# Layer 0: VectorE divides the attention output ahead of the feed-forward operations of the same slice

### What is the reference?

```python
xn = layernorm(x)
q, k, v = split_heads(xn @ Wq.T + bq), split_heads(xn @ Wk.T + bk), split_heads(xn @ Wv.T + bv)  # 16 heads of 8
attn = softmax(einsum('hbnd,hbmd->hbnm', k, q) / sqrt(128))          # no causal mask
s = merge_heads(einsum('hbnm,hbmd->hbnd', attn, v)) @ Wo.T + bo
h = silu(xn @ (w_gate / 127).T) * (xn @ (w_up / 127).T)              # 384 hidden
g = silu(h @ (w_down / 127).T)
x = x + s * g
```

### What does the change do?

In layer 0, the only layer without a causal mask, the call of the feed-forward's VectorE operations moves from ahead of the division to behind it in the same slice. The call does something in slices 1, 3, 5 and 7, the division in slices 1 and 2, so only slice 1 has another order: reciprocal and product of half 0 first, then the two feed-forward products. Nothing is added or taken away.

```diff
@@ VectorE's body of attention_layer, in each slice s
-                    if nxt is not None:
+                    if nxt is not None and causal:
                         F.vector(dve, nxt, q, s)
                     if s in (1, 2) and prev is not None:
...
                         dve.tensor_tensor(m.o[:, k, :].rearrange("p (h d) -> p h d", d=HD), heads[:, :, 0:HD],
                                           m.rsum[:, k, :].unsqueeze(2).broadcast_to([P, HEADS, HD]), ALU.mult)\
                            .then_inc(norm_dve.sem, 1)
+                    if nxt is not None and not causal:
+                        F.vector(dve, nxt, q, s)
                     if s == turn_new + 1 and new is not None and rope:
```

### Where does the old version spend its time?

How to read it: one execution, slowest core, us unless ns; L and a number is a source line. 1 busy time by engine, 2 the same in 40 slices (tenths; PEclk the granted TensorE clock), 3 DMA queues, 4 the chain that set the end, 5 groups by cost and what they waited for, 6 DMA issues and landing times. The chain is left out here.

```text
span 1956.9 us, 42808 instructions
## 1 busy us (share of the span) xinstructions
PE 1591.2 (81%) x12584; PEld 1115.3 (57%) x12585; DVE 1146.8 (59%) x3797; ACT 897.2 (46%) x2117; POOL 580.8 (30%) x830
## 2 busy tenths in 40 slices
PE   0788888885999959998997598788874958888887
PEld 0555555552344436776996366565553745666665
DVE  3667777753565525443443577877772237778784
ACT  0456666661344433333553365555541314555554
POOL 0011111101344335652222243544443012333331
PEclk9899999996999988998998698988896978999999
DMA  6423222217960000001222533333311423444542
GB/s 223 98 60 72 65 65 65 65 34 210 290 209 1 1 1 23 28 27 45 62 62 77 140 90 89 90 85 85 85 30 40 127 57 87 104 90 89 108 87 50
DMA packets 213918, 162.06 MB, mean 83 GB/s; under 512 B 21981, under 2 KB 196927, under 8 KB 213414
## 3 DMA queue, kind: packets, MB, share of 16 engines
q1 hardware_dynamic: 197360, 134.01, 26.7%
q0 software_dynamic: 10496, 19.31, 4.0%
q10 hardware_dynamic: 5942, 7.24, 1.1%
HBM read 69.11 MB, written 92.80 MB: 83 GB/s over the span
## 5 line engine op out<-in xcount | busy, mean ns | idle before, releaser
L472 ACT ACTIVATE prob<-T 128x384 f32<-128x384 f32 (+1 forms) x768 | 363.8, 525 | 125.8 <-PE T L291 89.7
L250 PE MATMUL S<-tri,ident_b 128*128 128x256 bf16 x512 | 150.3, 294 | 104.2 <-DMA stack<-parts_dram 60.4
L574 DVE TENSOR_REDUCE rowmax<-S 128x1 f32<-128x128 f32 x512 | 144.6, 282 | 127.9 <-PE S L269 125.0
L575 DVE TENSOR_REDUCE rowmax<-S 128x1 f32<-128x256 f32 x512 | 211.3, 413 | 0.0
L577 DVE TENSOR_REDUCE rowmax<-S 128x2 f32<-128x512 f32 x256 | 164.4, 684 | 54.9 <-PE S L273 54.9
L313 PE MATMUL O<-prob,vaug 128*32 128x256 f32 (+1 forms) x3072 | 188.5, 365 | 1.4 <-ACT prob L472 1.4
L694 POOL TENSOR_TENSOR X<-X,gated 128x256 f32<-128x256 f32 (+1 forms) x48 | 35.2, 734 | 430.9 <-DVE gated L635 429.7
L269 PE MATMUL S<-stack 65*128 65x256 bf16 x512 | 149.1, 291 | 0.0
L250 PE MATMUL T<-tri,ident_b 128*128 128x256 bf16 x512 | 147.0, 287 | 1.6 <-DMA stack<-shift 1.0
L289 PE MATMUL T<-stack 128*128 128x256 bf16 x512 | 146.0, 285 | 0.0
L460 ACT ACTIVATE oTn<-O 128x256 f32<-128x256 f32 x192 | 73.5, 383 | 148.1 <-PE O L313 146.3
(11 more groups left out here) (404 smaller groups left out, 3967.9 us busy)
## 6 DMA issues: line engine op xcount, KB each, us to landing
stack<-parts_dram SPq DMA_DIRECT2D x192, 192.0 KB, 4.1
parts_dram<-parts SPq DMA_DIRECT2D x96, 192.0 KB, 2.3
sparse_x<-zeros SPq DMA_DIRECT2D x1, 16896.0 KB, 61.8
sparse_y<-zeros SPq DMA_DIRECT2D x1, 16896.0 KB, 121.9
parts_dram<-parts SPq DMA_DIRECT2D x96, 128.0 KB, 1.9
parts_dram<-parts SPq DMA_DIRECT2D x96, 64.0 KB, 1.6
prob<-sparse_x SPq DMA_DIRECT2D x72, 64.0 KB, 1.8
sparse_y<-prob POOLq DMA_DIRECT2D x72, 64.0 KB, 1.8
```

The source lines that it names most:

```text
L250: pe.matmul(bank[:, 0:384].rearrange("p (a c) -> p a c", a=3)[:, 0:3:2, :], m.ident_b[:, :], m.tri2[:, tri, :, :], start=True, stop=False, ...
L472: act.activation(m.prob[:, h % PRING, 0:W], m.T[h % 2][:, 0:W], ACT.Exp, scale=scale)\
L574: dve.tensor_reduce(m.rowmax[:, 0, h:h + 1], S[:, 0:128], AX.X, ALU.max)
L575: r = dve.tensor_reduce(m.rowmax[:, 1, h:h + 1], S[:, 128:384], AX.X, ALU.max)
```

### How long did it take before?

| what | value |
|---|---|
| median of 3 runs | 1957.41 us |
| the runs | 1976.72, 1957.41, 1954.32 us |
| the profiled execution | 1959.36 us, span 1956.9 us |
| PE, DVE, ACT, POOL busy over the span | 81%, 59%, 46%, 30% |
| 240 to 340 us (layer 0): PE, DVE, ACT busy | 87.00, 71.86, 62.52 us of 100 |
| the same stretch: granted TensorE clock, DMA share | 0.98, 0.31 |

### What was expected?

The prediction took TensorE, busy 87% of layer 0's steady stretch, to set the pace. An earlier division would gain 14 x 0.88 = 12.3 us at most, 11 taken after small losses, giving 1946 us, range 1938 to 1956.

### Did it help?

Faster: a run takes 0.92% less time than it did.

| | before | after |
|---|---|---|
| median | 1958.8 us (7 runs, 1954.32 to 1976.72) | 1945.27 us (7 runs, 1938.65 to 1951.33) |
| ratio after/before, 95% interval | | 0.9908 [0.9881, 0.9935] |
| profiled span | 1956.9 us | 1944.7 us |
| last operation of layer 0 starts at | 447.85 us | 427.82 us |
| from there to the end of the span | 1509.1 us | 1516.9 us |

The kernel is faster by 13.5 us in the medians; the ratio itself stands for 18.0 us of 1958.8 and its interval for 12.7 to 23.3 us. In this pair of profiled executions layer 0 is 20.0 us shorter, and layers 1 to 3, whose order did not change, are 7.8 us longer. The experiments say how much of each is lasting.

The account below looks back on a forecast made before the run.

Parts of the forecast that it names:

- The wait on the path: Layer 0: TensorE's transposed row maxima wait 28.4 us in 14 turns for VectorE's division, with nothing else to do.
- The size of the step: Layer 0, each of 14 turns: the division and the transposed maxima behind it start 0.88 us earlier.
- the 11 that it kept of its 12.3 us: Layer 0: 14 x 0.88 us is 12.3 us gained at most, of which the forecast took 11.
- waits behind: Waits on VectorE's maxima, the exponentials and the shift transfers, expected to take a little of the 12.3 us gain.
- The feed-forward products 0.5 us later: VectorE, layer 0: the two products come 0.54 us later, but the next matmul needing them is slices away.
- the other case: The products' 0.54 us delay reaches TensorE, the earlier maxima only wait elsewhere: 7.6 us more, 1965 us; no own chance given.
- 12.3 us at most: Layer 0: the most the swap could gain, 0.88 us in each of 14 turns.

### Why was the prediction right, and where it was short?

The forecast was 1946 us in a range of 1938 to 1956; the kernel took 1945.27 us. The main cause of the gain is the one it named: the first half's division on VectorE releases bank M some 0.8 us earlier in each of 14 turns, so TensorE's transposed row maxima, which must wait for that bank, start earlier, and everything behind them in TensorE's order moves up.

- **The wait on the path.** The forecast took TensorE's wait for the division, 2.0 us in each of 14 turns, as time in which it has nothing else to do. Right: the wait fell from 28.4 to 16.9 us over 14 turns, 0.82 us each, and a turn at full clock from 23.39 to 22.61 us, 0.78 us. With two extra VectorE products of 0.75 us put ahead of the division, and the new order kept, the wait went back to 26.2 us over 14 turns, the turn to 23.3 to 23.4 us and the whole time to 0.9991 [0.996, 1.0022] of before. So it is the division's lateness that costs, and not the place of the feed-forward products.
- **The size of the step.** The forecast took 0.88 us a turn from one turn of the timeline. In that turn it was exactly right: the transposed maxima started 2.03 us behind VectorE's normalisation and now start 1.15 us behind it. But two kinds of turn alternate, and in the other kind the two feed-forward products held the division back by only 0.79 us, and the maxima start 0.79 us earlier. 14 turns make 11 to 12 us, close to the 11 that it kept of its 12.3 us. It meant the difference as something lost to waits behind; the turn shortened by as much as the wait, so no such loss is seen, and its one turn was the longer of the two kinds. The stretch of 13 turns says the same without the clock: 304.7 us with the old order and TensorE kept at work, 293.4 with the new order, 11.3 us apart.
- **The feed-forward products 0.5 us later.** The forecast said that no one waits for them, and priced the other case at 1965 us. They were late and no one waited: the turn shortened by as much as the wait did.
- **"12.3 us at most".** The forecast set 14 times 0.88 us as the most that could be gained. This was wrong within layer 0. Each kernel was profiled twice, and layer 0's last operation started 20.0 us earlier in the first pair and 15.1 us earlier in the second. The step that failed counts what the wait costs by its length alone. In the kernel before, TensorE's granted clock falls from 1.00 to 0.50 behind some of these waits, and in the slow piece the 16 value matmuls take 1.94 us instead of 1.07; most turns with such a piece are 1.2 to 1.4 us longer. Two profiles of before have a mean clock of 0.97 and 0.98 over the 13 turns, two of the changed kernel 1.00. That the idle time is the reason, and not the order as such, was shown from both sides, in one profile each: with the old order and 14 matmuls that compute nothing useful filling 1.7 us of the wait, the clock stayed at 1.00 and the 13 turns took 304.7 us instead of 311.6 and 309.5; with the new order and the wait made 1.9 us long again, the clock was at 0.97 and they took 310.1 us. So the clock adds 5 to 7 us to the 11 of the order within layer 0.
- **The near hit.** That the median lies within 1 us of the forecast is in part luck. The forecast had no term for the clock, layer 0 alone gained more than it allowed, and the medians moved by less than the ratio of the same runs says (13.5 against 18.0 us).

The Trainium skill, "TensorE: Matmul & The Clock Gate" (section "Part 1: The HAM clock gate"), states that TensorE's clock is gated by how busy the engine was, at 1.2 or 2.4 GHz. The trace agrees: the granted clock is 0.50 in the slow piece and 1.00 elsewhere, and 1.94 against 1.07 us for 16 matmuls of the same shape is near the factor of two.

Where the account does not close: 11 and 5 to 7 us make 16 to 18; the ratio stands for 18.0 us, in an interval from 12.7 to 23.3, but the medians differ by only 13.5. The time from layer 0's last operation to the end was 1509.1, 1523.8, 1516.5 and 1516.4 us in the four profiles with a late division and 1516.9 and 1522.9 us in the two with the early one, with the same order of work; its spread is 15 us, so the 7.8 us that layers 1 to 3 took longer in the first pair need no effect of the change. Whether the clock's share is seen in the whole time stays open: the kernel with the filled waits measured 0.9978 [0.9941, 1.0015]. Open, too, is why only some of the waits are followed by a slow piece. It is not a matter of chance from run to run: in both profiles of the kernel before, the matmuls directly behind the wait were slow in the second, fifth, eighth and eleventh of the 14 turns, and with the two extra products in the first, third, fifth, seventh, tenth and twelfth.

### What carries over to other kernels?

In an engine's fixed order, put the operation that frees a shared bank ahead of work that no one waits for soon; the gain per turn was here the time by which the passed work had held it back (0.79 or 0.88 us), which can be hoped for as long as its own input is already there and the engine that waits has nothing else to do. A wait of TensorE can cost more than its length, so look at the granted clock of the stretch and at the durations of the same matmuls right behind the wait. Judge a change of 1% by the stretch that it touches as well as by the whole time: here the rest of the kernel moved by 15 us from profile to profile with nothing changed in it.

### What did the runs show of the hardware?

Not expected: behind single waits of 1.8 to 2.1 us, once in otherwise well filled turns (TensorE busy 20.17 of 23.39 us), the granted clock fell to 0.50 in some turns, in all three profiles that had these waits unfilled (0.97, 0.98, 0.97 over 13 turns). With waits of at most 1.3 us, or with 1.7 us of the wait filled by matmuls into an unread part of a bank, it was 1.00 over the 13 turns in all three profiles. In the kernel before, the fall came in every third turn from the second to the eleventh, the same in both profiles, and in the first profile also about 1 us behind the first wait.
